# Products that nobody reads in the score banks of the second attention

**Profile.** The page is one execution under the profiler, slowest core; times in us unless marked ns, Lnnn a source line. Parts: engine busy times, 40 slices in busy tenths (PEclk is TensorE's granted clock), DMA queues, the critical chain, the costliest instruction groups (busy, mean ns, idle before and its releaser), DMA issues.

```text
span 404.1 us, 12788 instructions
## 1 busy us (share of the span) xinstructions
PE 351.6 (87%) x5267; PEld 189.4 (47%) x5267; DVE 297.8 (74%) x541; ACT 231.8 (57%) x489; POOL 158.6 (39%) x339
## 2 busy tenths in 40 slices
PE   7677789898999999999789898967999997999993
PEld 4234446666676767675466332321333333453441
DVE  5996958678659788798689888786897843436465
ACT  1725566767666766665762756575776893422200
POOL 7264646456466767385174110100000161144333
PEclk9985559899899999999999789998999999999999
DMA  7500000000000000100000000050000000000000
GB/s 217 159 22 5 2 6 4 6 4 4 24 6 6 5 8 5 29 5 3 2 3 5 2 2 26 0 171 1 2 2 1 3 2 2 0 1 2 0 27 26
DMA packets 11991, 8.08 MB, mean 20 GB/s; under 512 B 4446, under 2 KB 11022, under 8 KB 11806
## 3 DMA queue, kind: packets, MB, share of 16 engines
q1 hardware_dynamic: 11934, 7.27, 6.2%
HBM read 5.94 MB, written 0.52 MB: 16 GB/s over the span
## 4 chain that ended last, share of the span: by engine, by line
PE 56%; DVE 26%; ACT 6%; issue 5%; POOL 2%; SPq 2%; DMA 2%; ACTq 0%; POOLq 0%; DVEq 0%
PE ps L1307 7%; PE ps L1212 6%; PE ps L1126 6%; PE ps L1157 6%; PE ps L1175 5%; DVE m_qk L849 5%; PE ps L1184 4%; PE ps L1138 3%; PE ps L1199 3%; PE ps L1096 3%; DVE m_qk L846 3%; PE ps L1002 2%; ACT arena L682 2%; PE ps L1293 2%; SPq L384 2%
## 5 line engine op out<-in xcount | busy, mean ns | idle before, releaser
L846 DVE TENSOR_REDUCE m_qk<-ps 128x2 f32<-128x1024 f32 x64 | 76.3, 1218 | 17.5 <-PE ps L1096 17.4
L682 ACT ACTIVATE arena<-ps 128x512 f32<-128x512 f32 x128 | 69.4, 595 | 27.9 <-PE ps L1138 27.2
L849 DVE TENSOR_REDUCE m_qk<-ps 128x2 f32<-128x1024 f32 x64 | 76.5, 1217 | 9.7 <-PE ps L1184 9.6
L697 ACT ACTIVATE arena<-ps 128x512 f32<-128x512 f32 x128 | 67.0, 588 | 15.0 <-PE ps L1199 14.4
L597 POOL TENSOR_TENSOR arena<-arena,eb 128x256 f32<-128x256 f32 x64 | 46.7, 729 | 60.0 <-ACT arena L682 31.3
L670 ACT ACTIVATE eb<-ps 128x512 f32<-128x512 f32 (+1 forms) x64 | 31.3, 541 | 27.5 <-PE ps L1126 27.5
L442 POOL TENSOR_SCALAR var<-mv 128x1 f32<-128x1 f32 (+1 forms) x14 | 2.7, 192 | 110.4 <-ACT eb L739 74.3
L1157 PE MATMUL ps<-arena,v_sb 128*20 128x128 f32 x1024 | 41.3, 290 | 0.0
L1212 PE MATMUL ps<-arena,v_sb 128*20 128x256 f32 x512 | 37.9, 391 | 2.2 <-DVE arena L854 2.2
L598 POOL TENSOR_TENSOR arena<-arena,eb 128x192 f32<-128x192 f32 x64 | 38.0, 594 | 0.0
L1126 PE MATMUL ps<-q_op,rel_k 49*128 49x24 bf16 (+1 forms) x1024 | 31.1, 222 | 3.9 <-ACT arena L682 1.6
(11 more groups left out here) (214 smaller groups left out, 535.3 us busy)
## 6 DMA issues: line engine op xcount, KB each, us to landing
rel_v<-in_relv_ext SPq DMA_DIRECT2D x1, 1024.0 KB, 8.8
eb<-in_w SPq DMA_DIRECT2D x2, 512.0 KB, 5.4
x_sb<-in_x SPq DMA_DIRECT2D x2, 256.0 KB, 3.3
q_op<-farT SPq DMA_DIRECT2D x32, 3.0 KB
q_op<-farT SPq DMA_DIRECT2D x32, 1.5 KB
out<-x_sb SPq DMA_DIRECT2D x8, 64.0 KB, 1.5
rows<-in_rows SPq DMA_DIRECT2D x1, 448.0 KB, 6.6
sel<-in_sel SPq DMA_DIRECT2D x1, 384.0 KB, 4.1
```

Source lines behind the costliest of these rows:

```text
L682: act.activation(p_ring[:, k % SLOTS_P, e, :], ps[:, bank, :], ACT.Exp).then_inc(sm["bank_free"], 1)
L697: act.activation(p_ring[:, v % RING, e, :], ps[:, bank, :], ACT.Exp).then_inc(sm["bank_free"], 1)
L846: dve.tensor_reduce(m_qk[:, u, n:H:PAIRS], ps[:, banks, :], AX_X, ALU.max).then_inc(sm["pair_free"], 1)
L849: dve.tensor_reduce(m_qk[:, IT * b + n, 2 * p:2 * p + 2], ps[:, banks, :], AX_X, ALU.max).then_inc(sm["pair_free"], 1)
```

**Old kernel.**

| What | Before |
|---|---|
| Median of the timed runs | 407.23 us (407.1 to 407.36) |
| The profiled execution | 405.9 us, span of the records 404.1 us |
| Granted TensorE clock, mean over the span | 0.934 |
| PE busy | 351.6 us (87%) |
| VectorE (DVE) busy | 297.8 us (74%) |
| ScalarE (ACT) busy | 231.8 us (57%) |
| Chain of waits that ended last | PE 56%, DVE 26%, ACT 6%, issue 5% |

**Computes.**

```
q = rope(src @ Wq); k = rope(src @ Wk_c @ Wk); v = src @ Wv_c @ Wv     # 16 heads of 8
attn = softmax(q @ k^T / sqrt(8))                                      # 512 x 512 per head
sa = (attn @ v) @ Wo
```

**Patch.** Ahead of each `sc2` product of batch 0's pairs 0, 1, 5 and 6, and behind the wait for its bank, TensorE makes one product (pairs 0 and 1) or two (pairs 5 and 6) of 128 rows, 128 by 512, bf16, from a constant tile, into the same bank. The `sc2` product then starts that bank anew (`start=True`), so nothing reads the added results. These are 48 products in all: 16 for pairs 0 and 1 and 32 for pairs 5 and 6.

```diff
+UNREAD = {(p, jt): 1 for p in (0, 1) for jt in range(IT)} | {(p, jt): 2 for p in (5, 6) for jt in range(IT)}
...
                     for e in range(2):
-                        pe.matmul(ps[:, bank_of(kind, u, n, e), :], k_op[64 * e:64 * e + KM, p, b * S + n * P:b * S + n * P + P],
+                        bank = bank_of(kind, u, n, e)
+                        busy(bank, UNREAD.get((u, n), 0))
+                        pe.matmul(ps[:, bank, :], k_op[64 * e:64 * e + KM, p, b * S + n * P:b * S + n * P + P],
                                   q_op[64 * e:64 * e + KM, p, b * S:b * S + S], start=True, stop=True).then_inc(sm["bank_full"], 1)
```

**Forecast.** TensorE at half clock was taken to hold the others up near 228 and 280 us, with VectorE's reductions binding next at the first. Sum: 407.2 - 1.1 - 1.7 + 0.65 + 0.9 + 1.5 = 407.5 us, range 403.8 to 411.0 us.

**Outcome.** Slower: a run takes 3.4% more time than it did.

The kernel became slower: the ratio to the kernel before is 1.0343 (95% interval 1.028 to 1.0407), some 14 us. The median of 11 runs is 424.36 us (418.34 to 430.24) against 406.70 us (10 runs of the kernel before). The ratio compares the faster executions of either kernel (within 1.5% of its fastest); the medians also hold executions in which TensorE was at half clock for longer (of the change: 416.98 us at a mean clock of 0.940, 420.39 us at 0.925, 430.24 us at 0.899).

A forecast was written before the change was run, and what follows sets the result against it.

The forecast's parts named there:

- Most of it falls into waits for VectorE: Pairs 0, 1, 5 and 6: most of the 13.8 us of added TensorE work hides in waits for VectorE.
- 3.05 us on the path: Unhidden added work: 0.65 us in pair 0, 0.9 us in pairs 5 and 6, 1.5 us in pair 6's last two tiles.
- The price of a tile: Key tile on TensorE: from 0.22 to 0.86 us in pairs 0 and 1, to 1.3 us in pairs 5 and 6.
- The clock near 228 us: First fall to half clock, some 6.6 us: added products fill the idle time ahead and keep full clock, gaining 1.1 us.
- VectorE's wait for the output projection: At the first fall, near 228 us: the 1.1 us VectorE lost waiting for PE is won back; its reductions bind next.
- The first fall: TensorE's clock falls from 2.4 to 1.2 GHz near 228 us, for some 6.6 us by the windows.
- The clock near 280 us: Second fall to half clock, some 3.4 us: added products keep the clock full, gaining half of it, 1.7 us.
- The other side: Clock falls as before; pair 1's tiles and pair 6's last two cost about 9.5 us: near 418 us; chance of slower 0.05.

**Why the prediction was wrong.**

It said 407.5 us, no change to speak of; the kernel became 3.4% slower. The main cause: the added products use all 128 rows of TensorE, and each parts two 50-row score products that had passed together. A key tile (the two score products of a pair of heads for 128 keys) went from 0.32 us to 1.27 us with one added product ahead of each score product and to 1.70 us with two, and most of this time lay on TensorE's own path. With the same number of products, columns and order, but 50 rows each, the kernel took 408.81 us, 0.8% over the kernel before in place of 3.4%.

- **"Most of it falls into waits for VectorE": the step that failed.** The prediction hid some 10.7 of its 13.8 us of added TensorE time in such waits and put 3.05 us on the path. Measured in the two stretches of the change, from the transposed maxima of pair 0 to those of pair 2 and from those of pair 5 to those of pair 7, TensorE's busy time grew by 14.7 us, although half clock took 3.3 us less there; 4.5 us of the growth went into idle time and 10.2 us made the stretches longer. All the idle time there had been 7.7 us before, 1.35 us in pairs 0 and 1 and 6.4 us in pairs 5 and 6. In pairs 0 and 1 none was left: the stretch became TensorE's own work, 17.29 of 17.29 us (13.13 of 14.48 us before). In pairs 5 and 6 idle time went from 6.4 to 3.2 us, so of 10.5 us of added busy time 3.1 us were hidden and 7.4 us were not. The plan gives TensorE its work in a fixed order: the products that VectorE waits for stood behind the added ones. VectorE's waits for rotary operands, at most 1.12 us in that stretch before, rose to 1.74 and 1.79 us at full clock, and to 3.23 us where half clock came on top.
- **The price of a tile: mis-sized.** Taken was 0.65 and 1.08 us more a tile, from 0.22 us a product and the loss of passing together, 13.8 us in all. Measured were 0.96 and 1.38 us by the tiles' rows, 18.7 us: a turn from 128-row to 50-row products or back takes 0.32 us, not 0.22. The kernel before already showed this turn: two score products with a 128-row product behind them took 0.32 us (261.55 to 261.87 us), while the 0.22 us were read between products on the same rows. The Trainium skill, "TensorEngine Tiling (Array Packing)", section Key Properties, says that changing the tiling mode drains TensorE. The trace agrees: at these turns the weights are loaded only at the product's own start (225.95 and 225.96 us), and at turns between 50-row products one product ahead (225.44 and 225.65 us).
- **The clock near 228 us: right, and worth little.** The prediction had the added products fill the idle time there and hold the clock. They did: the clock in pairs 0 and 1 went from 0.76 to 1.00, and 3.5 us of half clock were gone. It was 1.00 in that stretch in the profiles of all five kernels with added products of 512 columns there, and 0.68 to 0.78 in the three without such products (one of these had 16 columns in their place). But VectorE's wait for the output projection, which was to vanish, stayed (1.10 and 1.14 us), as the added products had taken TensorE's time. With added products of 50 rows in place of 128 the stretch took 13.83 us, 0.65 us less than in the kernel before. Half clock showed up elsewhere: at 252 us in the change, and with the products of pairs 0 and 1 alone as a clock of 0.74 in pairs 5 and 6, which became 3.05 us longer with nothing added to them. That it is the same fall, moved, is not shown. The first fall was also a little longer than the prediction read: 6.8 us by its windows, not 6.6 us; the sum does not use it.
- **The clock near 280 us: wrong.** It was to stay full, a gain of 1.7 us. It fell as before. The added products could not fill the idle time ahead of it: they come behind `max2`, and TensorE stood 1.59 us before a `max2` (at 278.31 us) that waited for VectorE's operands, so that it was busy 0.72 of 2 us in the window at 276 us, against 0.95 before. Why the clock fell there is not shown: in the kernel before TensorE also stood 1.59 us, ahead of a `max2` at 271.45 us, and the clock was still full at 278 us.
- **The other side: right in size by luck, wrong in reason.** The prediction saw 418 us if the clock fell as before. The profiled execution took 416.98 us at a mean clock of 0.940 against 0.934; half clock took 1.6 us less than before in the stretches from pair 0 on.

Is it the columns? With the added products cut to 16 columns the kernel was still 1.8% slower, and pairs 0 and 1 took 3.2 us more at nearly the same clock (0.78 against 0.76). With full columns but the added products of both heads ahead of both score products, which pass together again, it was 1.7% slower, and the two stretches were 2.1 and 3.0 us longer than before at full clock. Shown, then: the rows of the added products cost the time, more than their columns. Pairs 5 and 6 alone cost 2.4%, pairs 0 and 1 alone 0.95%. Open: why the clock falls where it does once work is moved, and how the extra 0.10 us of a turn divides between weight load and anything else.

**What to carry to other kernels.**

Price a filler (work added only to keep an engine busy) by the turn it makes on its engine, not by its own length: look at which rows its neighbours use, whether they pass together, and what stands behind it in order. Give a filler on TensorE the same rows as its neighbours; here that took the loss from 3.4% to 0.8%, and, with the order changed too, to 0.3% with an interval that holds 1. Even then the clock that it held bought no gain that can be told: idle time of an engine that others wait for is no free space, and where one fall was filled, these traces show half clock at other places. Add up the idle time of the stretch before hiding work in it, and see whether the filler stands in the order where the idle time is: one that comes behind a waiting product cannot fill that wait.

**What the runs showed of the hardware that was not expected.**

- A turn between a 128-row and a 50-row product of 512 columns took 0.32 us from start to start, one between 50-row products 0.22 us. A product of 128 rows and 16 columns still put a tile of two score products at 0.87 us, where two score products with a 128-row product behind them took 0.32 us before.
- With 50 rows each, added and score products of the two heads passed together although the order names one head's two and then the other's: 0.44 us for all four.
